# A graph-attention layer on one core: x loaded by partition quarters, adjacency loads asked for later, a third PSUM buffer for the x product

**Profiler page.** One profiled execution on the slowest core, in us unless ns is written; L12 is line 12 of the kernel. 1 busy time (PEld: TensorE's weight loads), 2 busy tenths in 40 slices (PEclk: granted clock), 3 DMA queues, 4 the chain that ended last, 5 costly groups with the idle time before them and its releaser, 6 DMA issues.

```text
span 1616.6 us, 37795 instructions
## 1 busy us (share of the span) xinstructions
PE 1556.9 (96%) x12685; PEld 1534.7 (95%) x12685; DVE 1488.4 (92%) x1916; ACT 1179.0 (73%) x1527; POOL 455.4 (28%) x660
## 2 busy tenths in 40 slices
PE   4879999999999999999999999999999999999996
PEld 3659999999999999999999999999999999999996
DVE  1669999999999999999999999999999999999996
ACT  2556777777777777777777777777777777776773
POOL 1001222333333223323232233232332232323220
PEclk9999999999999999999999999999999999999998
DMA  6227677877777588686968687777858777787761
GB/s 107 98 71 108 80 104 97 123 93 105 111 102 113 77 125 115 100 115 82 133 87 120 86 123 103 111 101 94 125 77 122 105 114 101 94 120 98 102 91 34
DMA packets 296416, 164.36 MB, mean 102 GB/s; under 512 B 11440, under 2 KB 290224, under 8 KB 296368
## 3 DMA queue, kind: packets, MB, share of 16 engines
q0 software_dynamic: 278976, 142.12, 67.2%
q1 hardware_dynamic: 17392, 21.80, 4.3%
HBM read 289.67 MB, written 8.42 MB: 184 GB/s over the span
## 4 chain that ended last, share of the span: by engine, by line
PE 86%; DMA 6%; issue 4%; ACT 2%; DVE 1%; POOL 0%; SPq 0%; POOLq 0%; DVEq 0%; ACTq 0%
PE acc L655 29%; PE acc L645 29%; PE acc L648 28%; DMA Pw<-in_x 6%; DVE Pw L504 1%; ACT P_hi L415 1%; PE acc L603 0%; ACT gates L342 0%; DMA R_row<-w_rows 0%; SPq L189 0%; DVE P_lo L514 0%; DMA w_rows<-w_in 0%; POOL adj_in L245 0%; PE acc L614 0%; ACT WV_hi L329 0%
## 5 line engine op out<-in xcount | busy, mean ns | idle before, releaser
L645 PE MATMUL acc<-WV_hi,P_hi 128*128 (+1 forms) x4096 | 1000.2, 283 | 13.4 <-ACT P_hi L415 13.4
L648 PE MATMUL acc<-WV_lo,P_hi 128*128 (+1 forms) x4096 | 998.7, 281 | 0.0
L645 PEld LDWEIGHTS acc<-WV_hi,P_hi 128*128 128x128 f32 x4096 | 775.2, 189 | 15.1 <-ACT P_hi L415 14.6
L648 PEld LDWEIGHTS acc<-WV_lo,P_hi 128*128 128x128 f32 x4096 | 773.4, 189 | 0.0
L415 ACT CAST P_hi<-Pw 128x1024 fp32r<-128x1024 f32 x512 | 536.4, 1048 | 323.7 <-DVE Pw L504 174.0
L504 DVE SCALAR_TENSOR_TENSOR Pw<-R_row,X,gatesT 128x512 f32<-128x512 f32 x1024 | 710.5, 746 | 3.0 <-DMA R_row<-w_rows 3.0
L514 DVE TENSOR_TENSOR P_lo<-Pw,P_hi 128x1024 fp32r<-128x1024 f32 x512 | 624.9, 1220 | 47.8 <-ACT P_hi L415 45.5
L655 PE MATMUL acc<-WV_hi,P_lo 128*128 (+1 forms) x4096 | 576.6, 283 | 0.0
L245 POOL DMA_DIRECT2D adj_in<-in_adj x512 | 330.5, 653 | 839.6 <-ACT gates L342 826.6
L342 ACT ACTIVATE gates<-adj_in 128x1024 uint8<-128x1024 bf16 x512 | 536.8, 1048 | 36.2 <-DMA adj_in<-in_adj 27.4
L655 PEld LDWEIGHTS acc<-WV_hi,P_lo 128*128 128x128 f32 x4096 | 527.9, 190 | 0.0
(11 more groups left out here) (58 smaller groups left out, 264.4 us busy)
## 6 DMA issues: line engine op xcount, KB each, us to landing
adj_in<-in_adj POOLq DMA_DIRECT2D x512, 256.0 KB, 5.3
Pw<-in_x SPq DMA_DIRECT2D x32, 256.0 KB
out<-y SPq DMA_DIRECT2D x64, 128.0 KB, 6.0
y<-in_x POOLq DMA_DIRECT2D x60, 128.0 KB, 5.9
R_row<-w_rows SPq DMA_DIRECT2D x16, 256.0 KB, 6.8
x_res<-in_x SPq DMA_DIRECT2D x4, 128.0 KB, 2.4
w_in<-in_L_gnn_W SPq DMA_DIRECT2D x1, 256.0 KB, 2.8
w_rows<-w_in SPq DMA_DIRECT2D x1, 32.0 KB, 2.1
```

What stands on the lines that cost most here:

```text
L645: nc.tensor.matmul(acc[r_][:, v, 0:HC], P_hi[:, u % 2, par, bass.ts(v, P)], WV_hi[:, k, :], start=(first and u == 0 and par == 0), stop=False)
L648: nc.tensor.matmul(acc[r_][:, v, 0:FOUT], P_hi[:, u % 2, par, bass.ts(v, P)], WV_lo[:, k, :], start=False, stop=False)
```

**Starting point.**

| | us |
|---|---|
| three runs: median (lowest to highest) | 1614.33 (1613.51 to 1614.94) |
| the profiled execution, its own time | 1618.34 |
| its span, in which all times below are counted | 1616.6 |
| PE busy in the span | 1556.9 (96%) |
| DVE busy | 1488.4 (92%) |
| ACT busy | 1179.0 (73%) |
| POOL busy | 455.4 (28%) |

**Reference program.**

```python
Wh = X @ W.T
s_i = Wh @ r[:256, 0]
s_j = Wh @ r[256:, 0]
e = s_i[:, None] + s_j[None, :]
e = where(e >= 0, e, 0.2 * e)
e = where(A == 0, -inf, e)
output = softmax(e, axis=1) @ Wh
x = layernorm(x + gelu(output))
```

**Patch.** The four `x_in` buffers are now 512 KB each and hold two pairs: `Pw0`, `Pw1`, `Pw2` and `x_res`. `Pw3` is still `xT`. A buffer is filled by four DMAs of 128 KB, one for each quarter of the partitions; in each the outermost dimension is now `q`, 32 partitions, and a partition receives 4 KB. SP asks for a buffer again when both its pairs have been transposed. The loops of the x stage are written out, pair by pair.

```diff
-        x_in = [Pw[1 + b // 2][:, b % 2, :] for b in range(4)]
...
+        x_in = [Pw[0][:], Pw[1][:], Pw[2][:], x_res[:].rearrange("p (s r) f -> p s (r f)", r=2)]
...
-        ps_wh = [acc[1][:, 2 * i:2 * i + 2, 0:FOUT + 2] for i in range(2)]
+        ps_wh = [half[:, :, 0:FOUT + 2] for half in (acc[1][:, 0:2], acc[1][:, 2:4], acc[0][:, 2:4])]
...
-        x_m = x.rearrange("(a m c q s r) f -> m c s a q (r f)", a=4, m=NC // 8, c=2, q=32, s=2, r=2)
+        x_m = x.rearrange("(a n q e) f -> n a q (e f)", a=4, n=NC // 4, q=32, e=4)
...
-            with sp.Fori(0, NC // 8) as m:
-                for b in range(4):
-
-                    sp.wait_ge(s_xT, 4 * m + (b + 1))
-                    sp.dma_start(x_in[b], x_m[m, b // 2, b % 2]).then_inc(s_x[b], 16)
+            for n in range(NC // 4):
+                if n >= 4:
+
+                    sp.wait_ge(s_xT, 2 * (n - 4) + 2)
+                for a in range(4):
+                    sp.dma_start(x_in[n % 4][32 * a:32 * a + 32].rearrange("p s f -> p (s f)"),
+                                 x_m[n, a]).then_inc(s_x[n % 4], 16)
...
-            load(0, 0, 0, 0)
-            load(0, 0, 0, 1)
             for i, value in enumerate((-0.5, EPS, -1.0 / FOUT, 1.0 / FOUT)):
                 nc.gpsimd.memset(consts[:, i, :], value).then_inc(s_const, 1)

+            pool.wait_ge(s_xT, 10)
+            load(0, 0, 0, 0)
+            pool.wait_ge(s_xT, 18)
+            load(0, 0, 0, 1)
...
+            copy_x(0)
+            copy_x(1)
+            for j in range(NP):
+                high_part(j)
+                if j + 2 < NP:
+                    copy_x(j + 2)
+                if NP - 4 < j:
+                    if j == NP - 3:
+                        act.wait_ge(s_adj[0], 64)
+                    gate(0, j - (NP - 3))
...
+            for j in range(NP - 1):
+                low_part_wh(j)
+                copy_s(j)
+                wh_maximum(j)
+            copy_s(NP - 1)
...
+            def wh_product(j):
+
+                pe.wait_ge(s_xTc, j + 1)
+                if j >= 3:
+
+                    pe.wait_ge(s_max, j - 2)
...
+            transpose_x(0)
+            transpose_x(1)
+            for j in range(NP):
+                wh_product(j)
+                if j + 2 < NP:
+                    transpose_x(j + 2)
```

More of the change, by code:

```diff
@@ L125, in narrow_path @@
         s_lo0 = sem("wv_lo_ready")
+        s_max = sem("wh_maximum_taken")
         s_vh = sem("v_hi_ready")
@@ L235, in _ @@
             applies(sp, main)
-        def two_on(m, b):
-            return (m, b + 2) if b < 2 else (m + 1, b - 2)
+        NP = NC // 2
         @block.gpsimd
@@ L315, in _, with copy_x, high_part @@
                            acc[1][:, 0, 0:2 * KT].rearrange("p (k c) -> p k c", c=2)).then_inc(s_wTc, 1)
[L317 to L324, removed]
+            def copy_x(j):
+                act.wait_ge(s_xT, j + 1)
+                nc.scalar.copy(xT[:, j % 2, :], ps_xT[j % 2]).then_inc(s_xTc, 1)
+            def high_part(j):
+                act.wait_ge(s_wh, j + 1)
+                nc.scalar.activation(V[:, 2 * j:2 * j + 2], ps_wh[j % 3][:, :, FOUT + 1], ACT.Exp,
                                      scale=ALPHA).then_inc(s_v, 1)
-                act.wait_ge(s_v, 4 * m + (b + 1))
+                act.wait_ge(s_v, j + 1)
                 for r_ in range(2):
[L328 to L337, removed]
+                    k = 2 * j + r_
+                    nc.scalar.activation(WV_hi[:, k, 0:FOUT], ps_wh[j % 3][:, r_, 0:FOUT], ACT.Copy,
+                                         scale=V[:, k:k + 1]).then_inc(s_hi0, 1)
             def gate(i, u):
@@ L439, in transpose_piece @@
                                     gates[:, i].bitcast(U32).rearrange("p g (b n) -> p g b n", n=32)).then_inc(s_mask, 1)
[L441 to L469, removed]
+            def copy_s(j):
+                dve.wait_ge(s_hi0, 2 * j + 2)
+                nc.vector.tensor_copy(S[:, 2 * j:2 * j + 2, :], ps_wh[j % 3][:, :, FOUT:FOUT + 2]).then_inc(s_s, 1)
+            def wh_maximum(j):
+                nc.vector.tensor_reduce(wh_max[:, 2 * j:2 * j + 2], ps_wh[j % 3][:, :, 0:FOUT], AX.X, ALU.max,
+                                        apply_absolute_value=True).then_inc(s_max, 1)
@@ new lines, in low_part_wh @@
+            def low_part_wh(j):
+                for r_ in range(2):
+                    k = 2 * j + r_
+                    dve.wait_ge(s_hi0, k + 1)
+                    nc.vector.scalar_tensor_tensor(out=WV_lo[:, k, :], in0=ps_wh[j % 3][:, r_, 0:FOUT],
+                                                   scalar=V[:, k:k + 1], in1=WV_hi_read[:, k, 0:FOUT],
+                                                   op0=ALU.mult, op1=ALU.subtract).then_inc(s_lo0, 1)
+            for j in range(NP - 1):
+                low_part_wh(j)
+                copy_s(j)
+                wh_maximum(j)
@@ L470, in _ @@
+            copy_s(NP - 1)
+            dve.wait_ge(s_s, NP)
             nc.vector.tensor_reduce(red[:, 0:1], S[:, :, 1], AX.X, ALU.max).then_inc(s_red, 1)
@@ L476, in _ @@
             nc.vector.tensor_scalar(s_i_cut[:], S[:, :, 0], neg_M[:], None, ALU.max).then_inc(s_cut, 1)
[L477 to L480, removed]
+            low_part_wh(NP - 1)
+            wh_maximum(NP - 1)
+            dve.wait_ge(s_max, NP)
             nc.vector.tensor_reduce(red[:, 2:3], wh_max[:], AX.X, ALU.max).then_inc(s_red, 1)
@@ L581, in _ @@
         def _(pe):
-            pe.sem_inc(s_xT, 4)
             pe.sem_inc(s_free, 2)
@@ L596, in _, with transpose_x @@
             pe.wait_ge(s_wTc, KT + 1)
-            def transpose_x(m, b):
-                pe.wait_ge(s_x[b], 16 * m + 16)
+            def transpose_x(j):
+                n = j // 2
+                pe.wait_ge(s_x[n % 4], 64 * (n // 4 + 1))
                 for r_ in range(2):
                     for k in range(KT):
-                        last = nc.tensor.transpose(ps_xT[b % 2][:, bass.ts(KT * r_ + k, P)],
-                                                   x_in[b][:, bass.ts(KT * r_ + k, P)], ident[:])
+                        last = nc.tensor.transpose(ps_xT[j % 2][:, bass.ts(KT * r_ + k, P)],
+                                                   x_in[n % 4][:, j % 2, bass.ts(KT * r_ + k, P)], ident[:])
                 last.then_inc(s_xT, 1)
-            def wh_product(m, b):
-                pe.wait_ge(s_xTc, 4 * m + (b + 1))
+            def wh_product(j):
+                pe.wait_ge(s_xTc, j + 1)
+                if j >= 3:
+                    pe.wait_ge(s_max, j - 2)
                 for r_ in range(2):
-                    pe.wait_ge(s_lo0, 8 * m + (2 * b + r_ + 1))
                     for k in range(KT):
-                        last = nc.tensor.matmul(ps_wh[b % 2][:, r_, :], xT[:, b % 2, bass.ts(KT * r_ + k, P)],
+                        last = nc.tensor.matmul(ps_wh[j % 3][:, r_, :], xT[:, j % 2, bass.ts(KT * r_ + k, P)],
                                                 w_ext[:, k, :], start=(k == 0), stop=(k == KT - 1))
                 last.then_inc(s_wh, 1)
[L618 to L627, removed]
+            transpose_x(0)
[4 more added lines that the diff above has]
+                    transpose_x(j + 2)
             pe.wait_ge(s_Rc, 1)
```

**Forecast.** The prediction took the x load, on about four engines, to bound the first 107 us. 7.0 + 0.49 + 30 x 2.36 + 2.0 + 0.1 = 80.4 replaces 107.16, so 1614.3 - 26.8 = 1587.5 us; range 1582.5 to 1598.

**Outcome.** The kernel now needs 2.2% less time.

| | median (lowest to highest), us | ratio to before, 95% interval |
|---|---|---|
| before | 1614.36 (1613.51 to 1614.94) | |
| changed | 1579.07 (1577.85 to 1580.06) | 0.9781 (0.9765 to 0.9798) |

The change saves 35.3 us, where 26.8 was forecast and 1582.5 was the low end of the range. The direction was right and the gain larger than any bound allowed.

What follows compares the result with a forecast made beforehand.

Steps and rivals of the forecast that it cites:

- What bounds the kernel, and why x is slow: First 107 us: PE waits for the x load, which four engines seem to carry at 98 GB/s, share 0.26 of 16.
- The load of a quarter: x load: a 128 KB load lands 2.4 us after issue, a 512 KB buffer some 3.7 us after its first issue.
- The start: Start of the x stage: first x buffer lands at about 5.7, PE starts on x at 7.0, up to 8.0 allowed.
- The pace of PE (Part 3): x stage: transposes 0.49 plus product 1.83 to 1.91 give 2.32 to 2.40 us a pair, taken as 2.36.
- The clock: Start of the x stage: PE's low clock spell costs 0.7 to 3.5 us, taken as 2.0.
- ACT and DVE as covers: x stage: ACT's pair of 1.62 and DVE's of 1.73 us do not stop PE; third PSUM buffer costed at nothing.
- the remark that two buffers would only just hold: x stage: with two PSUM buffers DVE is done 2.7 us after ACT's first step, just when PE comes.
- The adjacency loads: Eight issues of 5.33 us move from the start to about 30 and 49 us; nothing is lost.
- The hand-over: From ACT's first step on pair 29 to the first main matmul: stays 16.8 us, costed at nothing, 1.5 either way.
- The sum of the x stage: ACT comes to pair 29 at 80.4 in place of 107.16, 26.8 us earlier.
- The third rival: Main stage: longer, moved code costs 28 pieces of 1.17, 33 us, so slower by 6 at 1620; chance 0.06.

**Why the prediction was right, and where it was too small.**

- **What bounds the kernel, and why x is slow:** right. A share of 0.26 was read as four engines; the single DMA with quarters outermost gave 0.25, the packet records show four at once, and the quarters alone gave 28.3 us. The rule of the Trainium skill ("DMA: Bandwidth & Descriptors", "Why a DMA increments its semaphore by 16 and not by 1") agrees with all three. The rule of the Trainium skill against the split ("DMA: Bandwidth & Descriptors", "Rules for kernel authors") does not hold here, since it takes for granted that the transfer uses all engines without the split.
- **The load of a quarter:** 2.4 us to landing was taken from `x_res`, and it took 3.7 at the median, with sixteen queued at once. The stock of buffers covers it: no transposes wait after the first.
- **The start:** forecast 7.0, measured 7.14, in part by luck. The first buffer was to land at 5.7 and W to set the start. W's last copy ended at 6.85, but the last thing that PE waited for was the load, which took 1.4 us longer than forecast.
- **The pace of PE (Part 3): the term that was mis-sized.** Forecast 2.36 us with 2.32 as the lowest, measured 2.185. The step that failed is the price of a product, 3.66 / 2 = 1.83 to 1.91. Both figures run to the modelled end of the last matmul, which a following instruction need not wait for. Sixteen matmuls take 3.66 and eight take 1.91, so eight more take 3.66 - 1.91 = 1.75, and that is what a product is worth in the changed kernel (12.93 to 14.68). The 0.49 of the transposes was taken from a group that had just waited; without a wait they take 0.44 (12.49 to 12.93). Together 2.19. Over 30 pairs the error is 30 x 0.175 = 5.2 us, about two thirds of it from the product. The 1.75 could have been had from the rows that were on the table; the 0.44 could not.
- **The clock:** forecast a loss of 2.0. The first two groups of transposes and the first product took 12.49 - 7.14 = 5.35 us, which at the full clock are 2 x 0.44 + 1.75 = 2.6: a loss of 2.7, inside the bounds. The column of the granted clock reads 1.00 there, so that this is the low level is told by the durations alone: 3.59 us from the product's first matmul (8.90 to 12.49), later 1.75.
- **ACT and DVE as covers:** right. The third buffer was costed at nothing in itself, and is worth nothing; the remark that two buffers would only just hold was true, and they hold.
- **The adjacency loads:** right that nothing is lost. What the move gains, 2.7 us, lies for the most part in the start.
- **The hand-over:** forecast 16.8, now 92.10 - 76.04 = 16.1 from ACT's first step on pair 29.
- **The sum of the x stage:** forecast 26.8, measured 31.9. The pace gives 5.2 more, the hand-over 0.7, the clock and the start take 0.8.
- **The main stage: the second fault.** The third rival had the mechanism, code that moves and pieces called issue, but was priced on one side only, as a loss. For a main stage that pauses less, the range got 1 us, from 1583.5 to 1582.5, and the sum nothing. The row of 797.73 busy of 800 was read as nothing to gain, and 2.3 us of idling stood in it. The loop of the kernel before lay in a bad place in ACT's code, and the change moved it out: 3.1 us by the stretches, 3.7 by the run that moves ACT's code alone. The pace by itself would have brought the forecast from 1587.5 to 1582.3, just under the range; with these 3.1 us it explains 8.3 of the 8.5 us that the forecast was short.

**What to carry to other kernels.**

Where a load by itself shows a small DMA share at a steady rate, look at the outermost dimension of its access pattern before buffers or order: a small one can confine the load to as many engines. Here splitting the load so that 32 stood outermost in place of 4 was worth 28.3 us, and deeper buffers without the split nothing. When a wait goes and the next engine sets the pace, take that pace from the starts of its instructions in a stretch without waits, not from the end of a group divided by its count; two groups of different counts give it as well, by their difference. And when a change moves code, price it on both sides: short pauses at the same place in each turn of a loop may be had back, or caught, by a shift of some instructions.

**What was not expected of the hardware.**

- Instructions that do nothing made the kernel before faster by 3.7 us (73 of them on ACT), and with 256 of them all six waits are there. The Trainium skill ("Runtime: NRT & Kernel Launch", "Instruction fetch mechanics") says that code is fetched in blocks of 256 instructions; the repeat after 256, seen in one run, agrees.
- Loads of 64 KB, four where there had been one of 256 KB, were no burden: 114 GB/s at a share of 0.41 kept PE full.
- Beside x on four engines the adjacency data cost x the same wherever it lay, at the start or in the middle: 1614.6 and 1615.2 us.
